# Moving the output sum of one stage from VectorE to GpSimd, in a non-local block followed by a binary convolution

**Profile.** The page is one execution under the profiler, slowest core; times in us unless marked ns, Lnnn a source line. Parts: engine busy times, 40 slices in busy tenths (PEclk is TensorE's granted clock), DMA queues, the critical chain, the costliest instruction groups (busy, mean ns, idle before and its releaser), DMA issues.

```text
span 1510.9 us, 30669 instructions
## 1 busy us (share of the span) xinstructions
PE 1391.1 (92%) x9148; PEld 823.9 (55%) x9148; DVE 1328.2 (88%) x2202; ACT 1189.0 (79%) x1740; POOL 438.3 (29%) x395
## 2 busy tenths in 40 slices
PE   5999999999999999999999989869999999999920
PEld 2666666666666666666666656544444444444400
DVE  5888899989998998998899998868888888999976
ACT  5888888888888888888888877736777777877876
POOL 4444345444444443454344443210000000000000
PEclk9999999999999999999999999979999999999965
DMA  6998888888888888988898898959999996666689
GB/s 191 193 202 208 210 215 210 209 217 206 213 206 216 203 208 208 222 200 210 212 218 206 211 231 188 223 142 342 328 319 333 330 325 257 237 239 241 241 321 388
DMA packets 656453, 358.08 MB, mean 237 GB/s; under 512 B 605600, under 2 KB 606496, under 8 KB 656160
## 3 DMA queue, kind: packets, MB, share of 16 engines
q1 hardware_dynamic: 656416, 357.63, 86.2%
HBM read 122.69 MB, written 83.89 MB: 137 GB/s over the span
## 4 chain that ended last, share of the span: by engine, by line
PE 86%; DVE 6%; issue 3%; DMA 3%; ACT 2%; POOL 0%; SPq 0%; DVEq 0%; ACTq 0%
PE psum L1083 21%; PE psum L997 21%; PE psum L923 14%; PE psum L924 14%; PE psum L925 14%; DMA out<-zb 2%; PE psum L969 2%; DVE p L706 1%; DVE p L710 1%; ACT zb L620 1%; DVE zb L914 1%; ACT raw L598 0%; DVE zb L849 0%; POOL tp L460 0%; DMA wwst<-wwT 0%
## 5 line engine op out<-in xcount | busy, mean ns | idle before, releaser
L706 DVE TENSOR_SCALAR_CACHE_REDUCE p<-psum 128x1024 f32<-128x1024 f32 x256 | 312.3, 1220 | 82.5 <-PE psum L997 82.5
L997 PE MATMUL psum<-tp 128*128 128x512 f16 x1536 | 375.0, 380 | 5.0 <-POOL tp L460 5.0
L710 DVE SCALAR_TENSOR_TENSOR p<-p,rden 128x1024 bf16<-128x1024 f32 x256 | 362.3, 1415 | 4.3 <-ACT p L521 3.8
L545 ACT ACTIVATE p<-psum,shift 128x1024 f32<-128x1024 f32 x256 | 284.7, 1112 | 91.1 <-DVE p L706 90.4
L521 ACT ACTIVATE p<-p,rden 128x1024 f16<-128x1024 f32 x256 | 293.9, 1148 | 71.3 <-DVE rden L689 69.9
L923 PE MATMUL psum<-pT,g 128*128 128x256 f16 x1024 | 279.5, 273 | 22.5 <-issue 20.3
L925 PE MATMUL psum<-pT,g 128*128 128x256 f16 x1024 | 279.7, 273 | 0.0
L924 PE MATMUL psum<-pT,g 128*128 128x256 bf16 x1024 | 279.6, 273 | 0.0
L997 PEld LDWEIGHTS psum<-tp 128*128 128x128 f16 x1536 | 147.9, 98 | 165.1 <-POOL tp L460 5.1
L474 POOL TENSOR_TENSOR y<-y 128x256 f16<-128x256 f32 x128 | 97.3, 761 | 453.6 <-DVE y L720 453.6
L468 POOL TENSOR_TENSOR x<-x 128x512 bf16<-128x512 f32 x126 | 193.8, 1538 | 23.4 <-ACT x L541 23.3
(11 more groups left out here) (133 smaller groups left out, 2272.4 us busy)
## 6 DMA issues: line engine op xcount, KB each, us to landing
xb<-x SPq DMA_DIRECT2D x32, 1024.0 KB, 8.3
z_scratch<-zb SPq DMA_DIRECT2D x32, 1024.0 KB, 10.3
out<-zb SPq DMA_DIRECT2D x64, 512.0 KB, 3.0
x<-x SPq DMA_DIRECT2D x31, 1024.0 KB, 5.8
xb<-z_scratch SPq DMA_DIRECT2D x44, 512.0 KB, 4.7
y_scratch<-y SPq DMA_DIRECT2D x32, 512.0 KB, 2.9
yb<-y_scratch SPq DMA_DIRECT2D x32, 512.0 KB, 5.4
words<-z_scratch SPq DMA_DIRECT2D x17, 512.0 KB, 5.5
```

The lines of the kernel that those rows point to most:

```text
L545: eng.activation(p32[:, t % 2], S[t % 2].rearrange("p a n -> p (a n)"), ACT.Exp, bias=shift[:, t % 2:t % 2 + 1], scale=SCORE_F, accum_out= ...
L706: eng.tensor_scalar(p32[:, t % 2], S[t % 2].rearrange("p a n -> p (a n)"), -SCORE_F, None, ALU.mult, ALU.min, accum_out=shift[:, t % 2:t % ...
L710: eng.scalar_tensor_tensor(p16_lo[:, nt % RING], p32[:, nt % 2], rden[:, nt % 2:nt % 2 + 1], p16[:, nt % RING, 0], op0=ALU.mult, op1=ALU.s ...
L997: last = eng.matmul(S[t % 2][:, h], tp16[:, par, 0, stat, rows], tp16[:, par, 1, mov, h * HALF:(h + 1) * HALF], start=(stat == 0 and mov = ...
```

**Starting point.**

- median of 3 runs: 1511.93 us (1510.13 to 1514.19)
- the profiled execution: time, span: 1512.75 us, 1510.9 us
- PE busy: 1391.1 us, 92%
- DVE busy: 1328.2 us, 88%
- ACT busy: 1189.0 us, 79%
- POOL busy: 438.3 us, 29%, none of it after 1240 us

**Reference program.**

```python
def _L0_conv_ref(x, Wg, bg, Wth, bth, Wph, bph, Ww, bw, gamma, beta):
    ...
    f = jnp.einsum('bnc,bcm->bnm', theta_x, phi_x)
    f_div_C = jax.nn.softmax(f, axis=-1)
    y = jnp.einsum('bnm,bmc->bnc', f_div_C, g_x)
    ...
    wy = conv1x1(y, Ww, bw)
    ...
    z = wy_bn.reshape(b, c, h, w) + x          # wy_bn: wy after batch normalization
    return z

def _block(x, weights, gamma, beta):           # x is z of layer 0
    a = _binary_act(x)
    bw = _binarize_weights(weights)
    y = jax.lax.conv_general_dilated(a, bw, window_strides=(1, 1), padding=((1, 1), (1, 1)), ...)
    mu = jnp.mean(y, axis=(0, 2, 3), keepdims=True)
    var = jnp.mean((y - mu) ** 2, axis=(0, 2, 3), keepdims=True)
    yhat = (y - mu) * jax.lax.rsqrt(var + EPS)
    out = yhat * gamma[None, :, None, None] + beta[None, :, None, None]
    return out + x
```

**Change tried.** In the stage of the second half, the sum L914 (128x1024, fp32 plus fp32 to fp32, 32 images) is formed by GpSimd instead of VectorE; GpSimd waits for ScalarE's scaled result and for z as VectorE did. The semaphore that tells SyncE that an output image is ready is split in two, one for each output half, because two engines now count it. The sums of the last stage stay on VectorE.

```diff
-        tout_ready, out_ready = sem("tout_ready"), sem("out_ready")
+        tout_ready, out_ready = sem("tout_ready"), [sem(f"out_ready{o}") for o in range(KT)]
...
-                    eng.wait_ge(out_ready, first + i + 1)
+                    eng.wait_ge(out_ready[half], i + 1)
...
@@ block.gpsimd
+            def turn_out(i, b, r, n):
+                wait_alone(eng, tout_ready, i + 1)
+                wait_alone(eng, z_loaded[r], 16 * (n + 1))
+                eng.tensor_tensor(tout[:, r], tout[:, r], zin[:, r], ALU.add).then_inc(out_ready[0], 1)
+
+            output_turns(eng, 0, turn_out)
...
@@ block.vector
                     if half == 0:
                         results(1, i, b, 4 * (r % 2))
+                        return
                     wait_alone(eng, tout_ready, first + i + 1)
-                    if half == 0 or b in ring_images:
-                        k = ring_images.index(b) if half else 0
-                        z = zin[:, k % 4 if half else r]
-                        eng.wait_ge(z_loaded[k % 4 if half else r], 16 * (first // 4 + (k // 4 if half else n) + 1))
+                    if b in ring_images:
+                        k = ring_images.index(b)
+                        z = zin[:, k % 4]
+                        eng.wait_ge(z_loaded[k % 4], 16 * (first // 4 + k // 4 + 1))
...
-                    eng.tensor_tensor(tout[:, r], tout[:, r], z, ALU.add).then_inc(out_ready, 1)
+                    eng.tensor_tensor(tout[:, r], tout[:, r], z, ALU.add).then_inc(out_ready[half], 1)
```

**Effect.** Slower: a run takes 0.64% more time than it did.

The changed kernel takes 1520.85 us (median of 7 runs, 1517.33 to 1524.78), the kernel before beside it 1512.44 us: 1.0064 times as long, 95% interval 1.0054 to 1.0075. The profiled execution's span is 1521.9 us after 1510.9 us.

The account below looks back on a forecast made before the run. The prediction took VectorE to bound the second stage: 4.33 + 1.45 = 5.8 us a turn, 6 us more over about 24 turns plus 4 us over the first six, 10 us slower. It forecast 1521 us, range 1503 to 1535.

Parts of the forecast that it names:

- VectorE sets the pace of the stage before the change, and TensorE is close behind: Second-stage loop before the change: VectorE's turn takes 5.55 us, TensorE's convolution 5.19 us an image.
- the prediction's bound for a free sum: Second stage, VectorE losing at most 0.8 us a turn: TensorE sets 5.19 us throughout, about 1504 us.
- Without the sum VectorE's turn is 4.33 us: Second-stage loop: taking L914's 1.22 us out of VectorE's turn leaves 4.33 us, under TensorE's 5.19.
- The sum on GpSimd takes about 2.3 us: Moved second-stage sum: estimated at 2.3 us, because half its size took GpSimd 1.15 us.
- A VectorE operation with two SBUF operands waits for it: Second-stage turn: all VectorE operations except L810 read two SBUF operands and are delayed by GpSimd's sum.
- the stretched operation of the earlier stage: VectorE operation with two SBUF operands, begun 0.09 us after a GpSimd operation: 2.14 us instead of 1.28.
- The cost is about 0.6 us where the sum falls beside L817 and the full 2.3 otherwise, half and half: Second-stage turn: overlap with L810 costs VectorE about 0.6 us, otherwise 2.3; half and half gives 1.45 us.
- The turn becomes 5.8 us, 10 us more in all: Second stage: 0.25 us more for about 24 turns, 6 us, and about 0.6 for the first six, 4 us.
- The last stage only shifts: Last stage: held by its stores, so it only shifts in time.
- The other way out, the sum settled beside L817 in every turn, at about 1504 us: Second stage: sum beside L810 and its following wait, TensorE sets 5.19 us, about 1504 us; faster given 0.29.

**Why the prediction was right.**

The main cause: GpSimd's sum and VectorE's operations with two operands in SBUF exclude each other. Where the sum fell, it held VectorE up by about 1.40 us a turn in the mean, more than the 1.14 us that VectorE was relieved of: a turn of the second stage went from 5.56 to 5.82 us, and the last stage began 9.74 us later. With the sum left out the kernel took 1502.77 us; with a clearing of the same length, which writes but reads nothing, 1499.93 us; with the whole sum 1520.85 us, after 1512.44 us before the change.

- **VectorE sets the pace of the stage before the change, and TensorE is close behind.** Right. With the sum taken from both engines, TensorE ran 815 convolution matmuls in 176.06 us without a break, VectorE waited for it in nearly every turn, and the kernel took 1502.77 us; the prediction's bound for a free sum was 1504.
- **Without the sum VectorE's turn is 4.33 us.** A little low. The prediction took off the whole recorded length of the sum, 1.22 us, but in the trace the next operation starts 1.13 to 1.14 us after the sum started. An unhindered turn comes to 4.42 us.
- **The sum on GpSimd takes about 2.3 us.** Right: 2.35 us where nothing is in its way, 2.46 us in the mean. It was scaled from an operation on half the columns, 1.15 us in an earlier stage.
- **A VectorE operation with two SBUF operands waits for it, L817 (which combines partial sums from PSUM with one SBUF operand; L810 before the change) doesn't.** Right. The first operation of the operand preparation took 2.57 instead of 0.41 us beside the sum, and 0.43 us inside a GpSimd clearing of 2.44 us; L817 kept its 1.30 us beside the sum. The Trainium skill, page "SBUF — State Buffer", section "Who interferes with whom", says that a VectorE instruction with two SBUF inputs contends with a GpSimd instruction that reads SBUF, not with one that only writes it, and that one with at most one SBUF input, outside the two-port modes, doesn't contend; by that rule the clearing had to be free and the sum had to block, and these lengths agree. One reading behind this step was off: the stretched operation of the earlier stage ended at 611.33 us, 0.20 us before GpSimd's end plus its own length (610.25 + 1.28), not just after, so it lost 0.86 of the 1.06 us of overlap. In the same way the full price of the sum was not 2.3 us but 2.16.
- **The cost is about 0.6 us where the sum falls beside L817 and the full 2.3 otherwise, half and half.** Right in the two prices: it is 0.53 us in one turn (L823, which adds the last partial sums, takes 1.22 instead of 0.69) and 2.16 us, in some turns 0.1 more, in the next. (L817 with its accumulator read takes 1.31 us in the trace, not the 1.4 that was put down; 2.3 less this and the 0.44 us wait behind it is 0.55.) The half and half was a guess for which the prediction gave no mechanism, and that it came out exactly is luck; the turns alternate strictly. The trace suggests why. ScalarE's chain from the end of L823 to the scaled image, which GpSimd waits for, takes nearly the same time in both kinds of turn: the sums begin 4.21 and 4.19 us after the L823 of the turn before ended (1376.20 to 1380.41, 1383.32 to 1387.51). A turn of VectorE without a hindrance, from the end of one L823 to that of the next, takes 4.42 us. So after an unhindered preparation the sum arrives just before L823 ends and stops the next preparation; this delays VectorE by 2.2 us, and the next sum then arrives beside L817. No run tested this alternation by itself.
- **The turn becomes 5.8 us, 10 us more in all.** The turn is 5.82 us and the stage ends 9.74 us later; the medians are 8.4 us apart. The parts were a little off and made up for each other: 4.42 + 1.40 us instead of 4.33 + 1.45 in the turn; 2.5 us lost by the end of the first six turns (at L817 1315.40 against 1312.93 us), not 4, then 0.30 us in each of 21 turns, not 0.25 in 24, and 1.0 us in the last ones. Only four of the first six turns before the change ran near TensorE's pace (5.15 to 5.40 us), the next two already at 5.55. That 1521 us lies within 0.2 us of the median is closer than this working could promise.
- **The last stage only shifts.** Not settled to the last microsecond: it took 58.7 us after 57.4 before, and in the other four kernels, one profile each, 57.9 to 58.3 us, so both lie just outside that spread, and whether part of the 1.3 us comes from the change stays open.
- **The other way out, the sum settled beside L817 in every turn, at about 1504 us.** It didn't come by itself, but it exists: made to wait until VectorE has finished the preparation, GpSimd's sum lies mostly beside L817, every turn is 5.16 us, TensorE sets the pace, and the kernel takes 1503.33 us, 0.9943 of the time before (0.9925 to 0.9960). Made to wait for the end of L823 instead, with the same work on every engine, it takes 1545.19 us.

**What to carry to other kernels.**

Before work is moved from a full VectorE to an idle GpSimd, sort VectorE's operations in that stretch by whether they read two operands from SBUF: beside those GpSimd's sum did not run in parallel here, and the move paid only when the sum lay beside VectorE's PSUM work and its waits. Such a place can be enforced with a wait, even if this makes the result later: here a wait that delayed each sum turned a loss of 0.64% into a gain of 0.57%. In a profile the sign is a VectorE operation whose length jumps (0.41 to 2.57 us) with its end just after the end of a GpSimd operation; VectorE's busy time doesn't tell it from work: it rose by 5.6 us although 32 operations had left the engine.

**What the runs showed of the hardware that was not expected.**

- GpSimd got its turn between VectorE operations that followed each other without a gap. With the sum held until L823 ended, the first preparation operation took its 0.42 us, as alone, GpSimd's sum came next (2.37 us from 1387.03 us), and the second, already started in the records at 1387.10 us, took 2.84 instead of 0.68 us.
- The two engines lost very different times. The sum was 2.35 us beside L817 and mostly 2.44 to 2.55 us where it began 0.2 to 0.3 us before L823 had ended, and L823 then kept its 0.69 us; VectorE's next operation was 2.16 us longer. This fits that the one that starts first runs to its end: the sum had only the rest of L823 to wait out, VectorE nearly the whole sum.
